# Thirty-two products of zeros added to TensorE's order in a two-layer attention and FFN kernel on eight cores

**Profiler page.** One profiled execution on the slowest core, in us unless ns is written; L12 is line 12 of the kernel. 1 busy time (PEld: TensorE's weight loads), 2 busy tenths in 40 slices (PEclk: granted clock), 3 DMA queues, 4 the chain that ended last, 5 costly groups with the idle time before them and its releaser, 6 DMA issues.

```text
span 113.9 us, 3033 instructions; the slowest of 8 cores (109.9 to 113.9 us)
## 1 busy us (share of the span) xinstructions
PE 103.8 (91%) x1102; PEld 71.8 (63%) x1102; DVE 78.2 (69%) x252; ACT 63.5 (56%) x173; POOL 49.1 (43%) x131
## 2 busy tenths in 40 slices
PE   6999899999997997999999959898999998989990
PEld 4784657986974695557965526575756664459740
DVE  1034006888889565965484789979997789797862
ACT  4003242066945713098007797888899996864720
POOL 6622004174388157006970878701111437546600
PEclk9999755999999999999999999999999999999996
DMA  1889999999999970003361740000000000000014
GB/s 44 253 209 293 267 342 337 331 337 351 337 345 345 342 194 10 0 0 98 94 188 49 202 118 0 6 3 0 6 0 0 6 0 0 0 0 6 3 46 138
DMA packets 6606, 15.09 MB, mean 133 GB/s; under 512 B 872, under 2 KB 5048, under 8 KB 5568
## 3 DMA queue, kind: packets, MB, share of 16 engines
q1 hardware_dynamic: 6448, 14.90, 41.6%
q10 hardware_dynamic: 144, 0.00, 0.1%
HBM read 12.27 MB, written 0.52 MB: 112 GB/s over the span
## 4 chain that ended last, share of the span: by engine, by line
PE 50%; DVE 19%; DMA 8%; SPq 6%; issue 5%; POOL 4%; ACT 4%; POOLq 1%; DVEq 0%
DMA wvo_in<-in_wvo 6%; PE bank_B L508 4%; PE bank_A L598 3%; PE bank_A L577 3%; PE bank_B L598 3%; PE bank_B L577 3%; PE bank_A L391 3%; PE bank_B L446 3%; SPq L378 2%; DMA chosen<-staged 2%; PE bank_A L701 2%; PE bank_A L456 2%; PE bank_B L562 2%; PE bank_B L523 2%; PE bank_A L745 2%
## 5 line engine op out<-in xcount | busy, mean ns | idle before, releaser
L391 PE MATMUL bank_A<-ident,arena 128*128 128x128 f32 x32 | 6.5, 303 | 0.9 <-issue 0.8
L1034 POOL TENSOR_TENSOR x<-x,bo 128x256 f32<-128x256 f32 x4 | 3.0, 772 | 8.5 <-DVE bo L1172 8.5
L391 PEld LDWEIGHTS bank_A<-ident,arena 128*128 128x128 f32 x32 | 3.9, 152 | 3.6 <-issue 2.1
L401 PE MATMUL bank_B<-idle 128*128 128x256 bf16 x24 | 5.2, 414 | 1.0 <-DVE idle L1123 1.0
L1363 DVE TENSOR_REDUCE mx<-bank_B 128x4 f32<-128x512 f32 x8 | 5.5, 687 | 0.8 <-PE bank_B L662 0.8
L1089 POOL CAST mxd<-mx 128x16 bf16<-128x16 f32 x4 | 0.8, 198 | 12.0 <-DVE mx L1363 12.0
L1363 DVE TENSOR_REDUCE mx<-bank_A 128x4 f32<-128x512 f32 x8 | 5.4, 683 | 0.7 <-PE bank_A L662 0.7
L896 ACT ACTIVATE arena<-bank_B,factor 128x512 f32<-128x512 f32 x8 | 5.5, 688 | 0.2 <-PE bank_B L690 0.2
L780 ACT ACTIVATE b<-bank_A 128x512 f32<-128x512 f32 x2 | 1.2, 597 | 7.9 <-PE bank_A L437 7.9
L896 ACT ACTIVATE arena<-bank_A,factor 128x512 f32<-128x512 f32 x8 | 5.4, 684 | 0.1
L1172 DVE COPY bo<-bank_A 128x257 f32<-128x257 f32 x1 | 0.4, 427 | 7.2 <-PE bank_A L456 7.2
(11 more groups left out here) (268 smaller groups left out, 349.2 us busy)
## 6 DMA issues: line engine op xcount, KB each, us to landing
w<-in_w SPq DMA_DIRECT2D x8, 1024.0 KB, 18.2
chosen<-wvo_in SPq DMA_DIRECT2D x8, 128.0 KB, 2.4
chosen<-staged SPq DMA_DIRECT2D x8, 128.0 KB, 2.5
tern_in<-in_tern SPq DMA_DIRECT2D x1, 768.0 KB, 6.8
wqk<-in_wqk SPq DMA_DIRECT2D x1, 512.0 KB, 3.7
x<-in_x SPq DMA_DIRECT2D x4, 128.0 KB, 5.1
ctx<-in_ctx SPq DMA_DIRECT2D x4, 128.0 KB, 5.8
wvo_in<-in_wvo SPq DMA_DIRECT2D x1, 512.0 KB, 7.0
```

What stands on the lines that cost most here:

```text
L391: mm = pe.transpose(bank[:, c * P:(c + 1) * P], t[:, c * P:(c + 1) * P], w.ident[:])
L401: pe.matmul(Bk[0][:, 0:D], w.idle[:, 0:P], w.idle[:], start=True, stop=True)
L1034: pool.tensor_tensor(w.x[:, t, :], w.x[:, t, :], w.bo[:, 0:D], ALU.add).then_inc(s.xb, 1)
```

**Old kernel.**

| what | value |
|---|---|
| time, median of 3 | 115.42 us (114.61 to 115.52) |
| profiled execution | 116.01 us, span of its slowest core 113.9 us |
| spans of cores 0 to 7 | 113.9, 109.9, 110.8, 109.9, 110.0, 112.7, 111.7, 110.9 us |
| granted TensorE clock of cores 0 to 7 | 0.961, 0.998, 0.989, 0.998, 0.992, 0.963, 0.990, 0.967 |
| TensorE busy, slowest core | 103.8 us, 91% of the span |
| VectorE, ScalarE, GpSimd busy | 69%, 56%, 43% |

**Task.**

```python
def reference(x, ctx_1024, ...):
    x = x + _L0_xattn_ref(ctx_1024, ctx_1024, _layernorm(x), Wk, Wv, bv, Wq, bq, Wo, bo)
    x = x + _L0_ffn_ref(_layernorm(x), Wc, bc, W1, b1, W2, b2)
    x = x + _L1_xattn_ref(_layernorm(x), ctx_1024, wq, wk, wv, wo, ln_gamma, ln_beta)
    x = x + _L1_ffn_ref(_layernorm(x), W, Wp, bp, sim, temp, Wd0, Wu0, ..., Wd3, Wu3)
    return x

def _L0_xattn_ref(k, v, q, Wk, Wv, bv, Wq, bq, Wo, bo):
    kp = jnp.einsum('bsd,ed->bse', k, Wk)
    vp = jnp.einsum('bsd,ed->bse', v, Wv) + bv
    qp = jnp.einsum('bsd,ed->bse', q, Wq) + bq
    probs = jax.nn.softmax(jnp.einsum('bqd,bkd->bqk', qp, kp) / jnp.sqrt(256.0), axis=-1)
    return jnp.einsum('bqd,ed->bqe', jnp.einsum('bqk,bkd->bqd', probs, vp), Wo) + bo
```

**Patch.** Thirty-two products of zeros are added to TensorE's order; each is recorded as a weight load and a product, 64 instructions. Twenty have 256 bf16 columns: three behind each of the two b1 stages, six behind the first two context transposes, six behind `fold_vo` and two behind `fold_bias`. Twelve have one column (the new stage `pad`): six behind queries.1 and six behind queries.3. Nothing else in the lists changes, and no semaphore is added.

```diff
 PE_ORDER = """
-    fold_qk b1.0 b1.1 ctx_T.0 ctx_T.1 fold_vo fold_bias x_T.0 x_T.1 queries.0 queries.1 tern_total scores.0 scores.1 values.0 values.1 probs_T.0
-    probs_T.1 router_fold attended.0 ctx_T.2 ctx_T.3 attended.1 x_T.2 x_T.3 queries.2 queries.3 x1_T.0 scores.2 x1_T.1 scores.3 logits.0 logits.1
...
+    fold_qk b1.0 keep.0.3 b1.1 keep.0.3 ctx_T.0 ctx_T.1 keep.0.3 keep.0.3 fold_vo keep.4.3 keep.4.3 fold_bias keep.4.2 x_T.0 x_T.1 queries.0 queries.1
+    pad.0.6 tern_total scores.0 scores.1 values.0 values.1 probs_T.0 probs_T.1 router_fold attended.0 ctx_T.2 ctx_T.3 attended.1 x_T.2 x_T.3 queries.2
+    queries.3 pad.0.6 x1_T.0 scores.2 x1_T.1 scores.3 logits.0 logits.1 centre b2_order choice_T.0 probs_T.2 values.2 probs_T.3 values.3 choice_T.1
...
+    def pad(unit):
+
+        bank, count = unit
+        for _ in range(count):
+            pe.matmul((A + Bk)[bank][:, 0:1], w.idle[:, 0:P], w.idle[:, 0:1], start=True, stop=True)
```

More of the change, by code:

```diff
@@ L72 @@
 PE_ORDER = """
-    fold_qk b1.0 b1.1 ctx_T.0 ctx_T.1 fold_vo fold_bias x_T.0 x_T.1 queries.0 queries.1 tern_total scores.0 scores.1 values.0 values.1 probs_T.0
-    probs_T.1 router_fold attended.0 ctx_T.2 ctx_T.3 attended.1 x_T.2 x_T.3 queries.2 queries.3 x1_T.0 scores.2 x1_T.1 scores.3 logits.0 logits.1
-    centre b2_order choice_T.0 probs_T.2 values.2 probs_T.3 values.3 choice_T.1 gather.0 gather.1 attended.2 attended.3 hidden.0.0 hidden.0.1 x1_T.2
-    x1_T.3 logits.2 logits.3 keep.0.4 choice_T.2 hidden_T.0.0 choice_T.3 hidden_T.0.1 gather.2 gather.3 results.0.0 results.0.1 results.0.2
@@ new lines @@
+    pad.0.6 tern_total scores.0 scores.1 values.0 values.1 probs_T.0 probs_T.1 router_fold attended.0 ctx_T.2 ctx_T.3 attended.1 x_T.2 x_T.3 queries.2
+    queries.3 pad.0.6 x1_T.0 scores.2 x1_T.1 scores.3 logits.0 logits.1 centre b2_order choice_T.0 probs_T.2 values.2 probs_T.3 values.3 choice_T.1
+    gather.0 gather.1 attended.2 attended.3 hidden.0.0 hidden.0.1 x1_T.2 x1_T.3 logits.2 logits.3 keep.0.4 choice_T.2 hidden_T.0.0 choice_T.3
+    hidden_T.0.1 gather.2 gather.3 results.0.0 results.0.1 results.0.2 results.0.3 hidden.1.0 hidden.1.1 hidden_T.1.0 c_T.0 c_T.1 hidden_T.1.1
@@ new lines @@
+    results.1.0 results.1.1 results.1.2 results.1.3 c_kv.0 c_kv.1 scatter.0 scatter.1 c_T.2 c_T.3 c_kT.0 c_kT.1 c_kv.2 c_kv.3 scatter.2 rounded_T.0
+    scatter.3 rounded_T.1 q_project.0 keep.0.3 q_project.1 c_kT.2 keep.0.10 q_T.0 keep.1.5 scores0.0 q_T.1 rounded_T.2 rounded_T.3 c_kT.3 keep.6.2
+    scores1.0 q_project.2 keep.2.2 q_project.3 scores0.1 keep.2.3 max_T.0 q_T.2 weights0.0 scores1.1 scores0.2 keep.3.6 q_T.3 weights1.0 max_T.1
+    keep.1.1 scores1.2 weights0.1 scores0.3 weighted.0 max_T.2 weights1.1 scores1.3 weights0.2 heads_T.0 keep.0.1 weighted.1 max_T.3 weights1.2
@@ L85 @@
+    heads_T.1 weights0.3 keep.0.2 weighted.2 keep.0.1 weights1.3 heads_T.2 keep.0.8 weighted.3 keep.0.1 heads_T.3 keep.0.9 o_rounded_T.0 o_rounded_T.1
+    keep.2.3 o_rounded_T.2 o_project.0 o_project.1 o_project.2 x3_T.0 x3_T.1 joint.0 keep.0.3 o_rounded_T.3 x3_T.2 o_project.3 base.0 x3_T.3 joint.1
+    joint.2 joint.3 base.1 base.3 base.2 down_T.0 down_T.1 up.0 down_T.2 up.1 down_T.3 up.2 up.3
 """
@@ L745, in up @@
         pe.matmul(A[t][:, 0:D], w.dnT[t][0:NR], w.wu[:], start=False, stop=True, skip_group_check=True).then_inc(s.up, 1)
-    stages = dict(keep=keep, b1=b1, fold_qk=fold_qk, fold_vo=fold_vo, fold_bias=fold_bias, tern_total=tern_total, router_fold=router_fold, centre=centre, b2_order=b2_order,
+    stages = dict(keep=keep, pad=pad, b1=b1, fold_qk=fold_qk, fold_vo=fold_vo, fold_bias=fold_bias, tern_total=tern_total, router_fold=router_fold, centre=centre, b2_order=b2_order,
                   ctx_T=ctx_T, x_T=x_T, queries=queries, values=values, scores=scores, probs_T=probs_T, attended=attended, x1_T=x1_T,
```

**Effect.** New time over old: 1.047, so slower.

The kernel with the change took 120.15 us (median of 4, 119.83 to 121.54) against 115.47 us (median of 4) before: a ratio of 1.047, 95% interval 1.032 to 1.061. It is slower by 4.7 us.

What follows compares the result with a forecast made beforehand. TensorE was taken to bound the stage of the first twenty products, core 0 setting the span. Each core ends near 109.9 + 2.2 - 0.25 + 0.6 = 112.5 us, gaining 1.4 from 113.9: 115.42 becomes 114.0 us, between 112.6 and 117.2.

Steps and rivals of the forecast that it cites:

- every core keeps the full clock: Folds ahead of the first queries: TensorE, busier with full-width products and without the gap, likely keeps full clock on every core.
- the 0.25 us of waiting for the copy of x: Core 1, first fold to queries: TensorE's only idle, 0.25 us, which the added products would hide.
- each core then ends near 109.9 us and what is added: End of the span: each core near 109.9 + 2.2 - 0.25 + 0.6 = 112.5 us, slowest gaining 1.4 us.
- the prediction's own 2.55 us: Net addition to each core's 109.9 us span: 2.2 us wide products, less 0.25 us hidden, plus 0.6 us one-column products.
- what is added is 2.2 us and 0.6 us: Twenty wide products at about 0.11 us cost 2.2 us; twelve one-column ones 1.2 us, of which 0.6 on the path.
- what is added is carried to the end one for one, 112.5 us on every core: From folds and queries to span end: additions carry through, each core ending near 112.5 us against 113.9 on the slowest.
- the strongest way to slower: half clock in the folds, 118.6 us: Folds: some core's clock still halves, paying 3.2 us; kernel 118.6 us, or about 117; slower by over 1% 0.25.

**Why the prediction was wrong.**

The prediction was 114.0 us, a gain of 1.4; measured were 120.15 us, a loss of 4.7, outside its range of 112.6 to 117.2.

**The main cause** is where the change puts the rest of TensorE's instruction stream, and not the time of what it adds. A record is one entry of TensorE in the trace, and its instructions come in blocks of 16 KB by a DMA queue of their own. The added 64 instructions move the scatter of the third tile's expert results (tile 2) onto the place in the stream at which the next block is fetched. The block occupies a DMA engine for 1.0 to 1.4 us just as the last expert results move; eight packets are left standing behind it, and the scatter waits 2.7 to 3.2 us on six of eight cores instead of 0.8 to 1.5. The kernel before with 64 nearly free instructions at its start, and none of the added stages, took 121.26 us against 116.09, with waits of 2.5 to 3.1 us on five cores (in its profile all eight cores also had a halved clock before 20 us, against three before, so not all of that is the scatter's). The whole change with 24 instructions fewer at the start took 117.41 us against 116.01, with waits of 0.17 to 0.51 us, while the unaltered change took 121.05 us on the same chip. In that pair the slowest cores were level up to the scatter (67.8 and 67.7 us) and 4.5 us apart behind it. So about 3.6 us of the 5.0 lost on that chip hang on the place, and about 1.4 us remain with all 32 products in and no long wait.

**What the long wait costs** has two parts. On core 4 all other packets had ended by 70.22 us and the last ended at 71.60, so the block cost the wait itself 1.4 us. Behind it the clock is at the lower of its two levels, 1.2 GHz: granted 0.72 from 71 to 74 us and 0.57 from 74 to 76 us, against 1.00 before. From the release of that scatter to the record 99 places behind it TensorE needed 6.4 to 7.6 us on the five cores with a halved clock, 4.9 us on the one with a long wait and a full clock, and 4.9 to 5.4 us before. On core 4 the two parts together are 2.6 us of its 5.5, on core 0, with 7.6 us behind its wait, 3.7 of 4.6. The Trainium skill, in "TensorE: Matmul & The Clock Gate", section "HAM oscillation — how this bites in real kernels", tells of the same pattern: a wait for a transfer lets the clock fall, and the next stage starts cold. The trace agrees on five of the six cores with a long wait, with 1.06 us for two products that take 0.60 on core 4. On the sixth, core 3, the clock stayed full behind 2.92 us of waiting.

**Step "every core keeps the full clock": failed.** Five of eight cores were at half clock behind the first bias products (three before). It was shorter, about 3.4 us against 6.8 on the two worst cores before; that the wide products (256 columns) did this is likely but not isolated. The slowest core then began its first queries at 18.62 us against 18.87, since the 2.2 us of products used up what the clock gave back. Core 1, undisturbed before and after, began them 2.31 us later; the 0.25 us of waiting for the copy of x that the products were to fill was still there, at 0.26 us. So this part alone gave the slowest core next to nothing, and with the twenty products alone the kernel took 116.85 us against 116.09.

**Step "each core then ends near 109.9 us and what is added": wrong base.** The 109.9 us are the fastest core's, while the time is the slowest core's. Core 0 was 4.0 us behind it and only 2.84 of them came of the folds. Core 6 had the full clock there and still took 111.7 us. With the prediction's own 2.55 us added that gives about 114.3 us, no gain on 113.9. The run with all products in and no long wait bears this out: 117.41 us against 116.01, a loss of 1.4 where a gain of 1.4 was forecast. So of some 6 us between forecast and measurement, 2.8 belong to this step and the one before, and the rest to the place in the stream.

**Step "what is added is 2.2 us and 0.6 us": nearly right.** Six wide products took 0.65 us at the full clock, 0.11 each as put. The six one-column products took 0.15 us, so twelve are 0.3 us, where the prediction had 1.2 us with 0.6 on the path. It had sized these bf16 products by a row of float32 ones (eight in 0.95 us).

**Step "what is added is carried to the end one for one, 112.5 us on every core": failed**, and this is the step that decided. The two cores that met no block at the scatter ended at 113.4 and 113.5 us, one above the sum; the other six ended at 116.5 to 119.4. The prediction looked for waits of the program's own and took TensorE's instructions to be always there. Yet the trace of before showed a stop of 0.78 us named "issue" in the middle of a stage, at record 700, and a queue with nine blocks of 16 KB, beside TensorE's 2298 records. In the kernels here four of these blocks begin to move with 713 to 779, 936 to 1032, 1214 to 1270 and 1450 to 1523 records begun; on core 0 before, the last seven lie 254 records apart in the mean (713 to 2240). The Trainium skill, "Runtime: NRT & Kernel Launch", section "Instruction fetch mechanics", says that instructions are refilled in blocks of 16 KiB, 256 instructions, by the sequencer's own DMA queue. The trace agrees in size, count and spacing. The section calls the cost of crossing a block mostly hidden. Here, behind the first 20 us, TensorE stopped for over 0.25 us without a semaphore at one crossing alone, there for up to 2.78 us; and at another a block made the wait for a transfer some 1.4 us longer, with the slower clock behind it.

**Step "the strongest way to slower: half clock in the folds, 118.6 us": wrong mechanism.** The clock did halve in the folds, but the slowest core began its queries 0.25 us earlier than before and not 3.2 us later.

**Why one engine's delay holds the scatter.** The late packets came 0.1 us apart at a total rate of 7 to 14 GB/s, after 150 to 280 GB/s, as from one engine of sixteen, and the wait is for all of them. The Trainium skill, "DMA: Bandwidth & Descriptors", section "Queues, rings and completion order", splits a transfer over up to 16 engines and lets each engine take turns between its queues by whole packets. The packets that stand until the block has ended agree with that. Which engine it was no record here tells.

**The stop at record 700.** In the profiled execution this cost the slowest core as much as the scatter. TensorE ran dry there for 0.49 to 1.49 us before and for 1.11 to 2.21 us after, on seven of eight cores; the block it stood for moved from 41.56 to 42.83 us on core 4 and TensorE went on at 44.28. On cores 2 and 4 the clock was halved behind this stop as well (granted 0.50 from 45.8 to 47.2 us on core 4). Core 4 had lost 2.9 us by 52 us in this way and 2.6 at the scatter. That the change makes this stop longer is not shown: the same kernel once more had none on two cores and 0.66 to 1.93 us on the others, and its two slowest cores lost 1.2 us between the queries and the scatter, against 3.7 and 3.8 us in the wait for it and behind. What sets the length on one core and not on another was not isolated. Nor was the 1 us that the twelve one-column products cost when they were alone.

**What to carry to other kernels.**

Instructions that do nothing still move everything behind them in the stream. When a small edit costs or gains far more than its rows, count the records of the engine up to each long wait, look where the instruction queue moves a block, and rerun the edit with the same count of instructions but without its work. On a long unrolled kernel, see that no block is asked for while a transfer moves that everything waits for; here 24 instructions fewer ahead of it were worth 3.6 us. And add a cost to the core that would be slowest once the gain is in, not to the fastest one.

**What the runs showed of the hardware.**

- The stop at record 700 stood at that record on 56 of the 64 profiled cores, in the kernel before and with 16 to 64 records added, whatever work stood there. It ended 1.2 to 1.6 us behind the end of a block's transfer (42.90 to 44.16 us on core 0 before, 42.83 to 44.28 on core 4 after).
- Blocks of 16 KB took 0.9 to 1.5 us later than 75 us into the span, and in the first 45 us, beside the loading of the weights, up to 2.7 us.
- The whole change, profiled twice, halved its clock before 20 us on five cores (0, 2, 3, 4, 6) and on four (0, 1, 4, 7). One such core is enough to lengthen the time, which is that of the slowest of eight.
- A long wait did not always halve the clock behind it: in each of the three profiles with long waits one core kept it full, behind 2.92, 2.57 and 2.61 us.
